# Both loops written out, and the experts' down projection in three f16 passes on value and remainder

**Profile.** The page is one execution under the profiler, slowest core; times in us unless marked ns, Lnnn a source line. Parts: engine busy times, 40 slices in busy tenths (PEclk is TensorE's granted clock), DMA queues, the critical chain, the costliest instruction groups (busy, mean ns, idle before and its releaser), DMA issues. The chain is left out here.

```text
span 393.5 us, 14292 instructions
## 1 busy us (share of the span) xinstructions
PE 321.3 (82%) x4552; PEld 261.3 (66%) x4553; DVE 244.3 (62%) x801; ACT 231.7 (59%) x676; POOL 213.5 (54%) x363
## 2 busy tenths in 40 slices
PE   1158679999999999999999986582599998989991
PEld 0056567878778787878787865571377676767771
DVE  5336545788999899999999895981233233323320
ACT  1045468999999889898998864462133332333330
POOL 7053647668777778686878684540023332333341
PEclk9999969999999999999999998777599999999996
DMA  2751895535444343435352500002212111111100
GB/s 73 154 201 27 275 281 124 122 81 122 100 107 109 95 105 96 108 93 124 78 132 71 131 12 16 7 31 70 51 39 59 43 51 50 49 45 52 57 15 0
DMA packets 85967, 33.99 MB, mean 86 GB/s; under 512 B 70125, under 2 KB 81943, under 8 KB 85926
## 3 DMA queue, kind: packets, MB, share of 16 engines
q1 hardware_dynamic: 83046, 28.84, 29.6%
q0 software_dynamic: 2304, 4.33, 3.3%
q10 hardware_dynamic: 576, 0.28, 0.2%
HBM read 28.48 MB, written 5.48 MB: 86 GB/s over the span
## 5 line engine op out<-in xcount | busy, mean ns | idle before, releaser
L491 POOL DMA_INDIRECT out_dram<-ffn_tiles,tile_in x40 | 38.8, 969 | 81.9 <-DVE ffn_tiles L949 81.6
L461 POOL TENSOR_TENSOR bias_m<-bias_in,halfmask 128x1024 f32<-128x1024 f32 x32 | 75.3, 2354 | 3.1 <-DMA bias_in<-in_fside_Bx16xSxS_dram 3.1
L941 DVE TENSOR_TENSOR ffn_tiles<-bank,ffn_tiles 128x128 f16<-128x128 f32 x40 | 11.7, 292 | 69.7 <-ACT ffn_tiles L637 69.7
L1056 PE MATMUL scoreT_ps<-ident,score 128*128 128x128 f32 x256 | 49.7, 288 | 0.5 <-issue 0.4
L1058 PE MATMUL scoreT_ps<-maxT,pick 128*128 128x128 bf16 x256 | 47.5, 225 | 0.0
L1222 PE MATMUL bank<-w2T,ffn_tiles 128*128 x320 | 46.3, 288 | 0.0
L644 ACT ACTIVATE ffn_tiles<-score_ps 128x512 f32<-128x512 f32 x40 | 23.9, 597 | 37.1 <-PE score_ps L1211 37.1
L439 POOL DMA_INDIRECT routed_rows<-row_out,dest x32 | 33.8, 1056 | 20.4 <-issue 16.7
L757 DVE SCALAR_TENSOR_TENSOR score<-bias_m,score_ps 128x1024 f32<-128x1024 f32 x32 | 39.1, 1221 | 7.0 <-POOL bias_m L461 5.5
L1056 PEld LDWEIGHTS scoreT_ps<-ident,score 128*128 128x128 f32 x256 | 37.4, 146 | 4.9 <-issue 0.9
L1222 PEld LDWEIGHTS bank<-w2T,ffn_tiles 128*128 128x128 f32 x320 | 38.7, 191 | 2.6
(11 more groups left out here) (200 smaller groups left out, 883.0 us busy)
## 6 DMA issues: line engine op xcount, KB each, us to landing
bias_in<-in_fside_Bx16xSxS_dram SPq DMA_DIRECT2D x64, 256.0 KB, 3.6
tile_in<-routed_rows SPq DMA_DIRECT2D x40, 68.0 KB, 1.9
ctx_in<-in_ctx_dram SPq DMA_DIRECT2D x32, 64.0 KB, 3.2
w2raw<-in_L_ffn_W_dram SPq DMA_DIRECT2D x1, 2048.0 KB, 16.1
out_dram<-ffn_tiles,tile_in POOLq DMA_INDIRECT x40, 2.3
routed_rows<-row_out,dest POOLq DMA_INDIRECT x32, 3.1
routed_rows<-filler SPq DMA_DIRECT2D x5, 68.0 KB, 1.6
routed_rows<-filler ACTq DMA_DIRECT2D x4, 68.0 KB, 1.6
```

The source lines that it names most:

```text
L461: nc.gpsimd.tensor_tensor(bias_m[:, b], bias_in[:, b], halfmask[:, :].rearrange("p (a s) -> p a s", a=1).to_broadcast([P, H, T]), ALU.add) ...
L491: nc.gpsimd.indirect_dma_start(out=out_rows, out_offset=bass.IndirectOffsetOnAxis(ap=tile_in[:, buf, W_ID:W_ID + 1].bitcast(U32), axis=0), ...
L1056: mm(o, score[:, b, 2 * r:2 * r + 2, :].rearrange("p h s -> p (h s)"), ident[:], is_transpose=True, start=True, stop=False, skip_group_che ...
```

**Starting point.**

| | before |
|---|---|
| median of 3 runs, us | 397.05 (395.8 to 397.93) |
| the profiled execution: time / span, us | 395.33 / 393.5 |
| mean granted TensorE clock, share of full speed | 0.948 |
| busy: PE / PEld / DVE / ACT / POOL, us | 321.3 / 261.3 / 244.3 / 231.7 / 213.5 |
| window 120 to 200 us (attention): PE / DVE / ACT busy, us | 74.84 / 74.15 / 72.37 of 80 |
| window 255 to 300 us: PE / DVE / ACT busy, us; clock | 31.31 / 17.84 / 16.30 of 45; 0.79 |
| window 300 to 350 us (tiles): PE / DVE / ACT busy, us; clock | 47.16 / 15.39 / 16.00 of 50; 1.00 |

**Computes.**

```python
q = (query @ Wq.T + bq); k = (key @ Wk.T + bk); v = (value @ Wv.T + bv)     # 16 heads of 8
scores = q k^T * scale + attn_mask + spatial_bias + directional_bias
x = x + tanh(g_xattn) * (softmax(scores) v @ Wo.T + bo)                    # after a layer norm of x

xf = layernorm(x)
expert_idx = argmax(xf @ Wr.T + br)
h = relu(xf @ W1[e].T + b1[e])                                             # 128 -> 512
y = h @ W2[e].T + b2[e]                                                    # 512 -> 128
x = x + tanh(g_ffn) * y[expert_idx]
```

**Change tried.** The hardware loops are replaced by Python loops, so that every step and turn has its own instructions with constant semaphore values and constant buffer addresses; the extra waits of the first and last steps are kept to those steps by `edge(n)`. The five words with the experts' numbers are loaded into TensorE's registers once, ahead of the first tile. The weights of the down projection are kept as an f16 value and an f16 remainder, as those of the up projection are: VectorE subtracts for all 16 weights and not for 8, and TensorE waits for that. The hidden activations are split in the same manner: ScalarE writes the Relu as f16, and VectorE writes `max(hidden, 0)` minus that, read from PSUM. The down projection is then 12 f16 matrix multiplications per tile, where it was 4 in f32, and it and the reuse of the PSUM half wait for VectorE's remainder. VectorE's order in a tile step becomes: hidden remainder, norm, final sum, token remainder.

```diff
@@ buffers
-        w2T = sb("w2T", [P, NE * F])
+        w2hi = sb("w2hi", [P, NE * F], F16)
+        w2lo = sb("w2lo", [P, NE * F], F16)
-        hid = free[:, 0:4 * F].rearrange("p (b c t) -> p b c t", b=4, c=FC)
+        hid = free[:, 0:4 * F].bitcast(F16).rearrange("p (b a c t) -> p b a c t", b=4, a=2, c=FC)
@@ loops (run_steps, run_tiles, and those of sp and pool likewise)
+        def edge(n):
+            return not LAST + VB - 1 <= n < NP - 3
         def run_steps(eng, step):
-            first = LAST + VB - 1
-            loops = (NP - 2 - first) // VB
-            for n in range(-2, first):
-                step(n, n % VB)
-            with eng.Fori(first, first + VB * (loops - 1) + 1, VB) as i:
-                for d in range(VB):
-                    step(i + d, (first + d) % VB)
-            for n in range(first + VB * loops, NP + LAST):
+            for n in range(-2, NP + LAST):
                 step(n, n % VB)
...
             steps(0, -4, TB)
-            with eng.Fori(1, NT // TB - 1) as i:
+            for i in range(1, NT // TB - 1):
                 steps(i, 0, TB)
             steps(NT // TB - 1, 0, TB + 1)
@@ scalar
                 for w in weights_of(n):
                     act.wait_ge(s("ewT_done"), w + 1)
-                    dst, cols = (w1hi if w < NE else w2T), slice((w % NE) * F, (w % NE + 1) * F)
+                    dst, cols = (w1hi if w < NE else w2hi), slice((w % NE) * F, (w % NE + 1) * F)
                     nc.scalar.copy(dst[:, cols], hid_ps[:, w % 2]).then_inc(s("ew_hi"), 1)
...
-                nc.scalar.activation(hid[:, buf % 4].rearrange("p c t -> p (c t)"), hid_ps[:, par], ACT.Relu
+                nc.scalar.activation(hid[:, buf % 4, 0].rearrange("p c t -> p (c t)"), hid_ps[:, par], ACT.Relu
                                      ).then_inc(s("hid_set"), 1)
@@ vector
                 for w in weights_of(n):
-                    if w < NE:
-                        dve.wait_ge(s("ew_hi"), w + 1)
-                        cols = slice(w * F, (w + 1) * F)
-                        v.tensor_tensor(w1lo[:, cols], hid_ps[:, w % 2], w1hi[:, cols], ALU.subtract
-                                        ).then_inc(s("ew_lo"), 1)
+                    dve.wait_ge(s("ew_hi"), w + 1)
+                    cols = slice((w % NE) * F, (w % NE + 1) * F)
+                    lo, hi = (w1lo, w1hi) if w < NE else (w2lo, w2hi)
+                    v.tensor_tensor(lo[:, cols], hid_ps[:, w % 2], hi[:, cols], ALU.subtract
+                                    ).then_inc(s("ew_lo"), 1)
...
+            def hidden_lows(turn, buf):
+                k, par = TB * turn + buf, buf % 2
+                wait(dve, "hid_set", k + 1)
+                v.scalar_tensor_tensor(out=hid[:, buf % 4, 1].rearrange("p c t -> p (c t)"), in0=hid_ps[:, par],
+                                       scalar=0.0, in1=hid[:, buf % 4, 0].rearrange("p c t -> p (c t)"),
+                                       op0=ALU.max, op1=ALU.subtract).then_inc(s("hid_lo"), 1)
...
-            run_tiles(dve, ((token_lows, 3, False), (finish, 0, False), (normalise, 4, False)))
+            run_tiles(dve, ((hidden_lows, 1, False), (normalise, 4, False), (finish, 0, False), (token_lows, 3, False)))
@@ tensor, weights
                         pe.wait_ge(s("ew_hi"), w - 1)
-                        pe.wait_ge(s("ew_lo"), min(w - 1, NE))
+                        pe.wait_ge(s("ew_lo"), w - 1)
...
-            pe.wait_ge(s("ew_lo"), NE)
+            pe.wait_ge(s("ew_lo"), 2 * NE)
+            words = [pe.value_load(table_e[0:1, turn:turn + 1], min_val=0, max_val=(1 << TB * EB) - 1)
+                     for turn in range(NT // TB)]
             def experts(turn):
-                k1 = slice(turn, turn + 1) if isinstance(turn, int) else bass.ds(turn, 1)
-                return pe.value_load(table_e[0:1, k1], min_val=0, max_val=(1 << TB * EB) - 1)
+                return words[turn]
@@ tensor, up and down
-                wait(pe, "hid_set", k - 1)
+                wait(pe, "hid_lo", k - 1)
...
-                wait(pe, "hid_set", k + 1)
+                wait(pe, "hid_lo", k + 1)
                 wait(pe, f"final{(buf - 2) % TB}", turn + (buf > 1))
                 o = out_ps[par][:, 0:E]
                 mm(o, ones16[:], b2hl[:, bass.ds(e * E, E)], start=True, stop=False)
                 for c in range(FC):
-                    last = mm(o, hid[:, buf % 4, c], w2T[:, bass.ds(e * F + c * P, P)], start=False, stop=(c == FC - 1))
+                    w = bass.ds(e * F + c * P, P)
+                    mm(o, hid[:, buf % 4, 0, c], w2hi[:, w], start=False, stop=False)
+                    mm(o, hid[:, buf % 4, 0, c], w2lo[:, w], start=False, stop=False)
+                    last = mm(o, hid[:, buf % 4, 1, c], w2hi[:, w], start=False, stop=(c == FC - 1))
                 last.then_inc(s("ffn_done"), 1)
```

More of the change, by code:

```diff
@@ L325, in _ @@
                          W2.rearrange("e d f -> d e f")).then_inc(s("ld_ew"), 16)
[L326 to L330, removed]
+            for p in range(VB, NP):
                 load_bias(p, p % 2)
@@ L356, in _ @@
                 load_tile(0, buf)
-            with sp.Fori(1, NT // TB) as turn:
+            for turn in range(1, NT // TB):
                 for buf in range(TB):
@@ L495, in put_tile @@
                 ).then_inc(s(f"outs{buf}"), 16)
-            with pool.Fori(1, NT // TB + 1) as nth:
+            for nth in range(1, NT // TB + 1):
                 for buf in range(TB):
@@ L782, in step @@
                     wait(dve, "rank_done", n - 8)
-                if live(n - 8) and isinstance(n, int):
+                if live(n - 8) and edge(n):
                     wait(dve, "logit_done", n - 7)
@@ L789, in step @@
                     wait(dve, "row_set", p - VB + 1)
-                    if isinstance(n, int):
+                    if edge(n):
                         wait(dve, "y_done", p + 1)
@@ L818, in step @@
                     wait(dve, "logit_set", p + 1)
-                    if not isinstance(n, int):
+                    if not edge(n):
                         wait(dve, "ln2_stats", n - 4)
```

**Estimate beforehand.** The prediction took TensorE to bound both changed stages. From 397.0 us it took off 16.5 (down projection), 4.5 (turns) and 1 (attention) and added 2.4 (second eight weights): 377.4, rounded to 378 us, range 370 to 387.

**Outcome.** Slower: a run takes 0.82% more time than it did.

The changed kernel takes 400.26 us against 396.98 us before (medians of 15 runs each, taken in turn); the ratio is 1.0082, 95% interval 1.0059 to 1.0105. It is slower by 0.8%, where 378 us was forecast.

What follows compares the result with a forecast made beforehand.

Steps and rivals of the forecast that it cites:

- TensorE bounds the kernel in both stages: Attention and tile stage: TensorE is the limit, busy 47.16 of 50 us in the tile window; VectorE and ScalarE some 15 each.
- Twelve f16 pairs at 57 ns: Down projection per tile: about 0.68 us instead of 1.09, 0.41 us less, so 40 tiles save 16.5 us.
- The up projection already runs the proposed form: Tile stage: the up projection's twelve f16 pairs take 0.63 us, 57 ns each, the price taken for the new down projection.
- Turn gaps: Tile loop: steps across a turn take 3.71 us instead of 2.45; about four gaps of 1.1 to 1.2 us go, 4.5 us.
- 1 us in the attention: Attention loop: no TensorE issue stalls seen at loop ends, so writing it out is credited with only 1 us saved.
- VectorE's remainder stays hidden: Tile step: the added 0.6 us VectorE operation finishes well before the down projection one step later, costing no time.
- 2.4 us more for the second eight weights: Before the first tile: VectorE's extra subtractions add 0.61 us to each of four PSUM ring turns, 2.4 us on the path.
- The rival that the prediction named: Down projection: TensorE's queue feeds pairs only every 136 ns, taking 1.63 us, 0.54 more; kernel near 416 us; slower given 0.04.

**Why the prediction was wrong.**

The forecast was 378 us (370 to 387), faster; the kernel became 0.8% slower, 400.26 us for 396.98.

**Main cause.** With f16 passes TensorE's array would need 2.15 us for a tile, but its instruction queue needs 2.7. The queue works out every run-time weight address, and waits, with instructions of its own, 23 per tile, that start 0.113 us apart in the trace: 23 x 0.113 = 2.6 us, and 2.715 us was measured. Taking 8 of the 23 away, by reading one fixed expert's weights in the down projection, brought the step to 2.147 us and the kernel to 378.0 us, and the queue then paused for 0.31 and 0.26 us in a step; taking the 8 of the up projection away instead brought 2.146 us and 381.2 us. With the old f32 down projection the array needed 2.452 us, more than 21 x 0.113 = 2.4 us, so the same arithmetic was hidden; there, removing 4 more of 19 instructions changed nothing (387.9 us for 388.2, loops written out in both).

Point by point:

- *TensorE bounds the kernel in both stages, so faster passes come straight off.* Right of the engine, wrong of its part: array and queue are two limits of one engine, and by the count above the second lay only some 0.1 us behind the first. A busy share of 47 of 50 us didn't show it.
- *Twelve f16 pairs at 57 ns need 0.68 us in place of 1.09, and 40 tiles save 16.5 us.* This is the step that failed. The array's price for the twelve passes was right, 0.68 us from the first pass to the next transpose with fixed addresses. But at run-time addresses the same stretch takes 1.01 us, and 0.21 us more pass before the next bias multiplication. The step went from 2.452 to 2.715 us: +0.263 x 39 = 10.3 us in place of -16.5. The f32 passes had also been read as 1.09 us where starts give 0.99, which is 4 of the 16.5 us. So it is partly luck that the kernel with fixed addresses in the down projection took 378.0 us, the very number of the forecast: its step is 0.305 us shorter than before, 12 us in 40 tiles, and the loops gave more than they were credited with.
- *The up projection already runs the proposed form at 57 ns.* It did so on credit. Its addresses were worked out while the long f32 passes ran; the change took away the passes that paid for them and added four more register operations. In the changed kernel the up projection still takes 0.65 us from first to last start; the lost time shows behind the transpose and in the down projection.
- *Turn gaps cost 4.5 us and go.* Right in sum. The tile stage before is 100.6 us from first to last up projection, 39 x 2.452 = 95.6, so 5.0 us lay in turns and the first steps; after, 105.7 for 39 x 2.715 = 105.9, nothing. The four turns were not alike, though: with the step behind them they cost 1.3, 1.6, 1.4 and 0.4 us.
- *1 us in the attention.* Too little. The attention step fell from some 6.5 us in the loop to 6.36 us, and the last context transpose starts at 218.5 us for 221.3: 2.7 us. The view of waits listed no idle TensorE at the ends of the loop, but the starts show the time. By the last transpose for the router, which starts at 254.0 us for 258.6, 4.6 us had been gained; where the further 1.9 us come from is open, for the f16 kernel that kept the loops also reached it 2.0 us earlier than the kernel before. Both loops written out alone gave 388.2 us against 395.1, a ratio of 0.979.
- *VectorE's remainder stays hidden.* Right. It takes 0.69 us, and with a quarter of it the kernel took 399.8 us.
- *2.4 us more for the second eight weights.* Near it against the kernel before: from the last transpose for the router to the first up projection it took 25.2 us for 22.3, 2.9 more. But the two kernels with written-out loops begin the first up projection at 274.7 us with the f32 down projection and 279.2 with the f16 one, 4.5 us apart. In the window 255 to 265 us the granted clock was 0.93 in the first and 0.67 in the second; how the 4.5 us divide between VectorE's subtractions and the lower clock was not taken apart, and the start of the tile stage varied by up to 4 us between the f16 kernels with written-out loops.
- *The rival that the prediction named, a queue that can't feed twelve register-addressed pairs,* was the right mechanism, but with a chance of 0.04, a price in the wrong place (1.63 us in the down projection, 416 us in all), and no count of instructions. The count was to be had from the kernel's text: four run-time weight addresses in the old down projection, eight in the new.

The sum of the spans, 393.5 to 397.3: the tile stage begins 1.7 us earlier, takes 105.7 us in place of 100.6, which is +5.1, and 0.4 us come behind it: +3.8.

The two halves of the change pull apart. Loops written out alone: 388.2 us. f16 alone with the loops kept: 414.8 us, a ratio of 1.047. Both: 400.3 us.

The Trainium skill bears on how this is read: its page Perfetto Trace Analysis, section Sequencer-only Instruction, says that the profiler reports only the execution of such an instruction and not its fetch, decode and semaphore wait. The trace agrees: the register operations of the down projection are recorded with 32 ns and start 113 ns apart.

**What to carry to other kernels.**

Before making a matrix stage's passes shorter, count what the engine's queue does per step beside them, each run-time address and each wait, and multiply by the measured distance of two of them (0.113 us here); the step is the larger of that and the array's time. Look where in the step the queue gets ahead: long passes pay for the address arithmetic of short ones, and the price of a sequence read next to them doesn't hold once they are gone. A chain of waits that names another engine is a suspicion; shorten that engine's work alone before believing it.

**What the runs showed of the hardware.**

- A register operation or wait of TensorE's queue lasts 32 to 51 ns in the record, but successive ones start 0.096 to 0.106 us apart with no multiplication between them, and mostly 0.112 to 0.13 us with one or two. A step of the changed kernel with no distance over 0.144 us took 2.68 us (308.261 to 310.939). One distance of 0.246 us stands in the stretch shown; what causes such longer ones stays open.
- Each different tensor or offset at a run-time index cost an operation: `w2hi` and `w2lo` at the same expert and chunk took one each.
- After the wait for the first tile the granted clock was 0.50 of full (1.2 of 2.4 GHz) in the kernel with written-out loops and f32, from 275 to 285 us. There it took 1.86 us from the start of a down projection to the next transpose and 4.37 us for a step, for 0.99 and 2.45 at the full clock:

```profile
279.01 2.07 PE L1217 MATMUL bank<-w2T,ffn_tiles 128*128 x8
280.87 0.42 PE L1191 MATMUL bank<-ident,ffn_tiles 128*128 128x128 f32 x1
```

The clock of the same kernel is in its windows (columns as in the windows above; the clock is the third number from the end):

```profile
280.00:285.00 5.00, 5.00 (x28) 3.92 (x27) 0.80 (x3) 0.86 (x2) 0.98 (x1) 0.50 0.05 16
...
290.00:380.00 90.00, 88.07 (x822) 67.98 (x821) 28.11 (x104) 30.45 (x70) 36.56 (x38) 1.00 0.17 48
```
